# Cross attention with the mask inside the low-part product and ScalarE normalising; a reordered opening and routing seam

**Profile.** How to read it: one execution, slowest core, us unless ns; L and a number is a source line. 1 busy time by engine, 2 the same in 40 slices (tenths; PEclk the granted TensorE clock), 3 DMA queues, 4 the chain that set the end, 5 groups by cost and what they waited for, 6 DMA issues and landing times. The chain is left out here.

```text
span 641.3 us, 11763 instructions
## 1 busy us (share of the span) xinstructions
PE 571.1 (89%) x3683; PEld 502.9 (78%) x3684; DVE 473.5 (74%) x924; ACT 326.9 (51%) x593; POOL 268.4 (42%) x278
## 2 busy tenths in 40 slices
PE   3489999999589999999999999898846999999993
PEld 3368888998377888888888888766745889989993
DVE  4779999996414988888888888497474675685672
ACT  2025544545136887887878788135303452572350
POOL 3524444483103444434444354115404783584311
PEclk9779999999589999999999999999557999999998
DMA  8133331110042232223222210351406482571100
GB/s 246 33 83 83 83 83 33 42 26 1 23 101 51 65 75 59 50 50 86 64 50 51 66 34 1 142 223 68 132 8 215 163 304 73 192 258 44 34 28 2
DMA packets 24122, 54.91 MB, mean 86 GB/s; under 512 B 4856, under 2 KB 9721, under 8 KB 22024
## 3 DMA queue, kind: packets, MB, share of 16 engines
q1 hardware_dynamic: 20328, 46.70, 24.8%
q0 software_dynamic: 2256, 5.55, 3.0%
q10 hardware_dynamic: 1488, 2.05, 1.1%
HBM read 33.28 MB, written 4.87 MB: 59 GB/s over the span
## 5 line engine op out<-in xcount | busy, mean ns | idle before, releaser
L935 POOL TENSOR_SCALAR h_p<-h_p,h_rs 128x1024 f32<-128x1024 f32 x64 | 72.4, 1132 | 116.1 <-DVE h_rs L1030 116.1
L1037 DVE TENSOR_REDUCE h_nmx<-h_psS 128x1 f32<-128x1024 f32 x64 | 78.2, 1221 | 28.4 <-PE h_psS L1116 27.0
L959 ACT CAST h_pTh<-h_psT 128x512 fp32r<-128x512 f32 x128 | 69.3, 590 | 31.3 <-PE h_psT L1074 31.3
L1017 DVE TENSOR_TENSOR h_pTl<-h_psT,h_pTh 128x512 fp32r<-128x512 f32 x128 | 81.5, 678 | 4.5 <-ACT h_pTh L959 4.5
L986 ACT ACTIVATE h_p<-h_psS,h_nmx 128x1024 f32<-128x1024 f32 x64 | 72.3, 1129 | 14.0 <-DVE h_nmx L1037 14.0
L1085 PE MATMUL h_psO<-h_pTh,h_vs 128*128 128x256 f32 x256 | 69.9, 306 | 3.0 <-DVE oT L1025 2.2
L1074 PE MATMUL h_psT<-ident,h_p 128*128 128x128 f32 x512 | 67.5, 273 | 1.4 <-DVE h_pTl L1017 1.2
L1074 PEld LDWEIGHTS h_psT<-ident,h_p 128*128 128x128 f32 x512 | 59.3, 141 | 11.4 <-issue 3.3
L341 POOL TENSOR_TENSOR a_p<-a_p,a_rs 128x616 f32<-128x616 f32 x32 | 39.0, 1220 | 64.6 <-DVE a_rs L445 64.5
L1085 PE MATMUL h_psO<-h_pTl,h_vs 128*128 128x256 f32 x256 | 63.6, 282 | 0.0
L1116 PE MATMUL h_psS<-h_kh,h_qs 128*128 128x512 f32 x128 | 55.9, 437 | 0.0
(11 more groups left out here) (305 smaller groups left out, 1455.3 us busy)
## 6 DMA issues: line engine op xcount, KB each, us to landing
wst<-in_m_w SPq DMA_DIRECT2D x16, 1024.0 KB
bias<-in_m_b SPq DMA_DIRECT2D x8, 640.0 KB, 6.1
h_kh<-h_hi SPq DMA_DIRECT2D x30, 128.0 KB, 2.3
h_kl<-h_lo SPq DMA_DIRECT2D x30, 128.0 KB, 2.3
fw<-in_f_w SPq DMA_DIRECT2D x8, 384.0 KB, 4.1
rows<-x_all SPq DMA_DIRECT2D x4, 518.0 KB, 3.5
a_qs<-a_qhi SPq DMA_DIRECT2D x16, 128.0 KB, 2.3
a_qs<-a_qlo SPq DMA_DIRECT2D x16, 128.0 KB, 2.4
```

The costliest lines, as they stand in the source:

```text
L935: pool.tensor_scalar(pr[:, u % 4], pr[:, u % 4], rs[:, u:u + 1], 0.0, ALU.mult, ALU.add).then_inc(pn_ready, 1)
L959: act.copy(pTh[u // QP % 2][:, hf * HK:(hf + 1) * HK, u % QP * P:(u % QP + 1) * P], psT[hf][:]).then_inc(pT_hi, 1)
L1017: vec.tensor_tensor(pTl[u // QP % 2][part], psT[hf][:], pTh[u // QP % 2][part], ALU.subtract).then_inc(pT_lo, 1)
L1037: vec.tensor_reduce(nmx[:, u:u + 1], psS[u % 2][:], AX.X, ALU.max, negate=True).then_inc(max_ready, 1)
```

**Timings so far.**

| | us |
|---|---|
| median of 3 runs | 638.0 (637.14 to 638.09) |
| the profiled execution | 643.13 |
| its span in the trace | 641.3, granted TensorE clock 0.935 of full |
| busy: PE, PEld, DVE, ACT, POOL | 571.1, 502.9, 473.5, 326.9, 268.4 |

**Reference program.**

```python
x = x + cross_attention(layernorm(x), ctx, ctx, mask, ...)      # 16 heads of 16, 77 context tokens
x = x + head_routed_attention(layernorm(x), ...)                # 4 of 16 heads of 64
x = x + context_mlp(layernorm(x), ctx)                          # gelu(x ctx^T) ctx
x = x + top1_moe(layernorm(x), ...)                             # 8 experts, 256 -> 1024 -> 256

# cross attention
scores = jnp.einsum('bhqd,bhkd->bhqk', Q, K) / scale            # scale = sqrt(16)
scores = jnp.where(mask == 0, -10000000000.0, scores)
attn = jax.nn.softmax(scores, axis=-1)
h = jnp.einsum('bhqk,bhkd->bhqd', attn, V)

# top-1 experts
probs = jax.nn.softmax(x @ w_router, axis=-1)
sel = jnp.argmax(probs, axis=-1)
out = sum over e of (sel == e) * max(probs) * (relu(x @ w1[e] + b1[e]) @ w2[e] + b2[e])
```

**Modification.** Cross attention: the product of `fill` and `drop` is gone. The stacked low-part product gets a query of its own, `qf`, whose other half holds constants (the masked score in three terms), and `kl` holds the mask's value in the rows of that half; two more transfers per pair place the high query into `qf`. The context mask enters the keys (`keep4`) when they are read from PSUM, which VectorE now does; ScalarE makes the masked high keys, VectorE all four low ones, by a head mask that is one throughout the half of the constants (`own4`). The high halves are sent when they are ready, before the low ones. From pair 2 on ScalarE normalises the rows (`shift`, made by GpSimd, as bias), in place of VectorE. Loads, GpSimd's constants and TensorE's value product come in another order ahead of the loop; `gxn` takes over the space of tiles no longer used.

Routing: a token's group comes from rounding, in place of a comparison over 16 x 26 and a sum; the shares' product writes to another bank and waits for `sent_ready` alone; GpSimd fetches three tiles of rows ahead of the boundary (one before) and splits expert 1's weights earlier; ScalarE's casts of expert 1 come earlier and those of expert 2 after the first normalised tiles.

```diff
--- before.py
+++ after.py
...
         sel, v_sb = sb("a_sel", [L, VC * VR]), sb("a_v", [L, B, D])
         vmask, vblk = sb("a_vmask", [VR, VC, HH]), sb("a_vblk", [VR, B, KD, VC, P])
         final = sb("a_final", [P, B * (NT - 2), 6])
         stats, mv = sb("a_stats", [P, 2, B, 6]), sb("a_mv", [P, 2, B, 2])
-        rstd, mhalf = sb("a_rstd", [P, 2, B]), sb("a_mhalf", [P, B])
+        rstd, shift, mhalf = sb("a_rstd", [P, 2, B]), sb("a_shift", [P, 2, B]), sb("a_mhalf", [P, B])
         xn, xnT, hT = sb("a_xn", [P, B, D]), sb("a_xnT", [P, KD, W]), sb("a_hT", [P, KD, W])
         qs = [sb(f"a_qs{i}", [P, 2, KD, W], F32R) for i in range(2)]
+        qf = [sb(f"a_qf{i}", [P, 2, KD, W], F32R) for i in range(2)]
         qhi, qlo = sb("a_qhi", [P, KD, W], F32R), sb("a_qlo", [P, KD, W], F32R)
...
         fw, bias_all = t["fw"], t["g_bias_all"]
         NF = NT - 2
-        gxn = sb("a_gxn", [P, 2 * CH, D])
...
             sp.dma_start(ctxT[:], io["ctxT"]).then_inc(c_in, 16)
             for b in range(B):
                 sp.dma_start(xv[:, b, 0:2, 0:D], io_x[:, b, 0:2, :]).then_inc(x_first, 16)
+            sp.dma_start(wo[:], io["xa_wo"]).then_inc(x_rest, 16)
+            sp.dma_start(bo[:], io["xa_bo"]).then_inc(x_rest, 16)
             for b in range(B):
                 sp.dma_start(xv[:, b, 2:NT, 0:D], io_x[:, b, 2:NT, :]).then_inc(x_rest, 16)
-            sp.dma_start(wo[:], io["xa_wo"]).then_inc(w_in, 16)
-            sp.dma_start(bo[:], io["xa_bo"]).then_inc(w_in, 16)
             sp.dma_start(t["g_wr"][:], io["f_wr"]).then_inc(gate_in, 16)
             sp.dma_start(t["g_br"][:], io["f_br"].to_broadcast([B * H2, H2])).then_inc(gate_in, 16)
...
             for n in range(NT):
-                to = qs[n % 2]
-                sp.wait_ge(q_lo, n + 1)
+                to, filled_to = qs[n % 2], qf[n % 2]
                 if n >= 2:
                     sp.wait_ge(s_ps, U * (n - 1))
-                sp.dma_start(to[low_half, 0].bitcast(F32), qhi[low_half].bitcast(F32)).then_inc(q_in, 16)
-                sp.dma_start(to[high_half, 1].bitcast(F32), qhi[high_half].bitcast(F32)).then_inc(q_in, 16)
+                sp.wait_ge(q_hi, n + 1)
+                for dest in (to, filled_to):
+                    sp.dma_start(dest[low_half, 0].bitcast(F32), qhi[low_half].bitcast(F32)).then_inc(q_in, 16)
+                    sp.dma_start(dest[high_half, 1].bitcast(F32), qhi[high_half].bitcast(F32)).then_inc(q_in, 16)
+                sp.wait_ge(q_lo, n + 1)
                 sp.dma_start(to[high_half, 0].bitcast(F32), qlo[low_half].bitcast(F32)).then_inc(q_in, 16)
                 sp.dma_start(to[low_half, 1].bitcast(F32), qlo[high_half].bitcast(F32)).then_inc(q_in, 16)
...
+            act.dma_start(mask_i[:], io["mask"]).then_inc(x_first, 16)
+            act.dma_start(bk[:], io["xa_bk"]).then_inc(x_first, 16)
             act.dma_start(wk[:], io["xa_wk"]).then_inc(c_in, 16)
-            act.dma_start(mask_i[:], io["mask"]).then_inc(c_in, 16)
-            act.dma_start(bk[:], io["xa_bk"]).then_inc(c_in, 16)
+            act.dma_start(wq[:], io["xa_wq"]).then_inc(w_in, 16)
+            act.dma_start(bq[:], io["xa_bq"]).then_inc(w_in, 16)
             act.dma_start(wv[:], io["xa_wv"]).then_inc(v_in, 16)
             act.dma_start(bv[:], io["xa_bv"]).then_inc(v_in, 16)
             act.wait_ge(warm, 1)
-            act.activation(bk4[:, 0], bk4[:, 0], ACT.Exp).then_inc(warm, 1)
-            act.dma_start(wq[:], io["xa_wq"]).then_inc(w_in, 16)
-            act.dma_start(bq[:], io["xa_bq"]).then_inc(w_in, 16)
+            act.activation(touch[:], touch[:], ACT.Exp)

...


+            def normalise(i, n):
+                upto(act, rstd_ready, i, 4, 2 * n + 2)
+                upto(act, xT_ps, i, 2, n)
+                for b in range(B):
+                    xc = xv[:, b, 2 * i + n, 0:D] if isinstance(i, int) else \
+                        xv[:, b, bass.ds(i * 2 + n, 1), 0:D].rearrange("p a d -> p (a d)")
+                    ins = act.activation(xn[:, b], xc, ACT.Identity, bias=shift[:, n % 2, b:b + 1],
+                                         scale=rstd[:, n % 2, b:b + 1])
+                ins.then_inc(xn_ready, 1)
+
+            def masked_high(m):
+                for g in range(GH):
+                    ins = act.activation(kh[:, m, :, :, g], khT[:, m], ACT.Identity, bias=0.0, scale=heads4[:, g:g + 1])
+                ins.then_inc(kh_ready, 1)
+
+            act.wait_ge(heads_ready, 1)
+            for q in qf:
+                for a, half in enumerate((high_half, low_half)):
+                    act.copy(q[half, a], fill[half].unsqueeze(2).to_broadcast([HP, KD, W]))
             act.wait_ge(keep_ready, 1)
-            act.wait_ge(k_ps, 1)
-            for m in range(KD):
-                for a in range(2):
-                    ins = act.activation(kT[:, m, a], psS[m][:, a, 0:B * L].rearrange("p (b l) -> p b l", b=B),
-                                         ACT.Identity, bias=bk4[:, m, a:a + 1], scale=HD1 ** -0.5)
-            ins.then_inc(k_sb, 1)
+            for a, half in enumerate((high_half, low_half)):
+                ins = act.copy(klT[half, :, a], drop[half].unsqueeze(1).to_broadcast([HP, KD, B, L]))
+            ins.then_inc(warm, 1)
             copy_x(0, 0)
-            act.wait_ge(w_in, 64)
+            act.wait_ge(k_sb, 1)
+            masked_high(0)
+            act.wait_ge(w_in, 32)
             query_high(0, 0)
+            masked_high(1)
             copy_x(0, 1)

...
                     if u == 0 and n + 1 < NT:
                         query_high(i, c + 1)
+                    if u == 2 and n + 2 < NT:
+                        normalise(i, c + 2)
...
                 pool.tensor_tensor(r, r, mhalf[:], ALU.pow).then_inc(rstd_ready, 1)
+                upto(pool, rstd_ready, i, 4, 2 * n + 1)
+                pool.tensor_tensor(shift[:, n % 2], mv[:, n % 2, :, 0], r, ALU.mult).then_inc(rstd_ready, 1)

             pool.memset(mhalf[:], -0.5)
...
                                     pattern=[[HD1, HH]], channel_multiplier=-1))
-            pool.tensor_tensor(heads4[:], heads8[:, 0:GH], heads8[:, GH:HH], ALU.add).then_inc(heads_ready, 1)
+            link(pool.tensor_tensor(heads4[:], heads8[:, 0:GH], heads8[:, GH:HH], ALU.add))
+            link(pool.memset(own4[:], 1.0))
+            for a in range(2):
+                link(pool.tensor_copy(own4[a * HP:(a + 1) * HP, a], heads4[a * HP:(a + 1) * HP]))
+
+            link(pool.memset(fills[:], -1024.0 * 9764864))
+            for above, value in ((1, -1024.0 * 760), (2, -1024.0), (3, 0.0)):
+                link(pool.affine_select(out=fills[:], in_=fills[:], compare_op=ALU.is_gt, fill=value, base=HP + above,
+                                        pattern=[[-HP, 2]], channel_multiplier=-1))
+            for a in range(2):
+                half = slice((1 - a) * HP, (2 - a) * HP)
+                link(pool.tensor_copy(fill[half], fills[half, a:a + 1]))
+            pool.sem_inc(heads_ready, 1)
...
             pool.memset(pr[:, :, HL:], 0.0).then_inc(consts, 1)
-            pool.wait_ge(klT_ready, 1)
+            power(0, 0)
             power(0, 1)
-            for m, a in ((0, 0), (0, 1), (1, 0)):
-                pool.tensor_tensor(kl[:, m, a], klT[:, m, a].unsqueeze(2).to_broadcast([P, B, GH, L]), kmask[:],
-                                   ALU.mult).then_inc(kl_ready, 1)
-            pool.wait_ge(w_in, 64)
+            pool.wait_ge(x_rest, 64)

...
             def variance(i, n):
                 at = i * 2 + n
                 par = n % 2
+                upto(vec, xn_ready, i, 2, n - 1)
                 for b in range(B):
                     ins = vec.bn_stats(stats[:, par, b, :], x_all[:, at + b * NT, 0:D])
                 link(ins, held=keep_ready)
                 for b in range(B):
                     ins = vec.bn_aggr(mv[:, par, b, :], stats[:, par, b, :])
                 link(ins)
+                vec.tensor_scalar(mv[:, par, :, 0], mv[:, par, :, 0], -1.0, None, ALU.mult)
                 vec.tensor_scalar(rstd[:, par, :], mv[:, par, :, 1], EPS, None, ALU.add).then_inc(var_ready, 1)

             def normalise(i, n):
                 at = i * 2 + n
-                upto(vec, rstd_ready, i, 2, n + 1)
+                upto(vec, rstd_ready, i, 4, 2 * n + 1)
                 upto(vec, xT_ps, i, 2, n)
                 for b in range(B):
                     ins = vec.tensor_scalar(xn[:, b], x_all[:, at + b * NT, 0:D], mv[:, n % 2, b, 0:1],
-                                            rstd[:, n % 2, b:b + 1], ALU.subtract, ALU.mult)
+                                            rstd[:, n % 2, b:b + 1], ALU.add, ALU.mult)
...
-            vec.wait_ge(x_first, 32)
+            vec.memset(touch[:], 0.0).then_inc(warm, 1)
+            vec.wait_ge(heads_ready, 1)
+            vec.tensor_scalar(filled[:, 0:1], fill[:], 0.0, None, ALU.is_lt)
+            link(vec.tensor_scalar(filled[:, 1:2], fill[:], 0.0, -4.0, ALU.is_lt, ALU.mult))
```

(159 more changed lines are left out.)

1 line of the change is left out of this document (removed).

**Forecast.** The prediction took opening, attention loop and seam each as serial with what follows, TensorE and VectorE both above 90% busy in the loop. Savings of 4.5 + 6 + 3.5 = 14 gave 624 us, 618 to 631 in 8 of 10 cases.

**After the run.** The edit saved 1.7% of the run time.

| | us |
|---|---|
| before, median of 4 runs | 638.05 (637.14 to 640.92) |
| changed, median of 4 runs | 627.64 (627.51 to 628.19) |
| ratio | 0.9825, 95% interval 0.98 to 0.985 |
| the profiled execution of the changed kernel, its span | 627.66, 625.9 |

The account below looks back on a forecast made before the run.

Parts of the forecast that it names:

- The opening: Start up to the first score product: fewer masking operations before the query's low half, high halves sent early; 4.5 us saved.
- The loop: Cross attention's steady loop: TensorE loses 36 mask products, VectorE the normalisation; 6 us saved over six to eight tiles.
- the rival that put the kernel at 642 us: Attention: ScalarE's normalisation makes TensorE wait in every tile and its masked keys delay the opening; about 642 us, slower 0.04.
- The seam: Between routing and experts: earlier weight split, cheaper ranking, shares' product without a wait, casts moved; 3.5 us saved together.
- the term at the boundary: Block boundary between routing and experts: three row fetches on GpSimd now hold it, no cost given; casts moved behind it save 1.
- the forecast of 2.7 us: Routing ahead of the block boundary: earlier weight split about 1.2 us, ranking 0.5, shares' product without its wait about 1.
- the moved casts: Behind the boundary: two weight casts of 1.99 us no longer precede the first tile's normalisation; 1 us saved.
- the 1.2 us of a VectorE operation stalled beside GpSimd's weight split: Seam: VectorE's 1.50 us operation runs while GpSimd splits weights, neighbours take 0.29; splitting earlier returns about 1.2 us.

**Why the prediction was right in direction and range, and 3.6 us too large.**

The main cause of the 10.4 us is the cross attention: an opening some 6 us shorter and a loop some 5 us shorter. With the attention changed and the routing and experts left as they were, the kernel took 628.85 us, beside 628.56 for the whole change and 638.9 for the kernel before on that chip: the attention's part alone gives 10.0 of 10.3 us.

- The opening was forecast at 4.5 us: fewer masking operations of VectorE ahead of the query's low half, and the high halves sent early. The mechanism is what the trace shows, and the term was too small: the first maximum of the scores came 5.8 to 6.7 us earlier (24.6 and 24.9 us, before 30.7 and 31.3). The low half started at 19.01 us (20.5 was assumed, 23.68 before), and with only two of the transfers left to issue the first score product followed it by 4.1 us, not 5.2. The opening was not put back alone. With both of the loop's loads put back, 6.8 us of the gain remained, the opening's and the seam's together.
- The loop was forecast at 6 us, because both TensorE and VectorE were above 90% busy and both lose work. The term was somewhat too large: from the first to the last maximum it took 105.6 and 106.2 us against 110.2 and 112.1, but up to 1.6 us of this is how much the first pair varies in one and the same kernel; behind the first pair the loop is 4.6 to 5.0 us shorter, and putting both loads back cost 3.6 us of the kernel's time. The reasoning that relieving either engine alone would gain little failed. VectorE set the period: a pair (one token tile of each batch) took 14.73 us before, 14.80 with the mask product gone and VectorE still normalising, 14.00 with VectorE relieved and a product of zeros in the mask product's place, and 13.76 with both. Relieving TensorE alone gave nothing. Relieving VectorE alone gave 0.80 us of 1.04, and then TensorE was busy in all of 55 us; the product's removal was worth the last 0.24. ScalarE took the normalisation with room to spare: TensorE waited 0.7 us for it in 55 us of the changed loop, so the rival that put the kernel at 642 us did not come true.
- The seam was forecast at 3.5 us. Against the kernel with the routing and experts left as they were, it gave 0.3 us in the times and 1.5 in the traces. This is the step that failed, and in it the term at the boundary, where the block ends and all engines meet. Ahead of the boundary the forecast of 2.7 us held: from the first routing operation to the last share 19.0 us with the old routing and 16.0 with the new. The three early row fetches were named as what would hold the boundary, but priced at nothing. GpSimd's drain, the row DRAIN with which an engine's queue closes the block, took 3.5 us behind one fetch and 5.9 behind three, ended 3.0 us after VectorE had finished, and kept every engine: last share to first expert product 7.5 us in place of 4.7, where 1 us less had been forecast from moving two casts behind the first normalisation. With one fetch ahead of the boundary and two behind it the drain was 3.6 us and the way 4.4 us, so the moved casts were worth 0.3 us and not 1. From the first routing operation to the end that kernel took 174.5 us, 3.4 less than with the old seam: nearly the 3.5 that were forecast. The three early fetches thus cost the changed kernel 3.1 us at the boundary and, by its own two traces, returned 1.2 to 1.5 in the expert tiles, 1.6 to 1.9 us net; the return alone is hardly clear of the spread of that stretch. The median of the kernel with one fetch ahead, 625.93 us, points the same way, without its interval being clear of the changed kernel's.
- Within the seam, the 1.2 us of a VectorE operation stalled beside GpSimd's weight split was right: 1.50 us before, 1.76 with the old order put behind the new attention, 0.29 with the split done earlier. VectorE's operation ended 0.14 and 0.16 us after GpSimd's in the two slow cases, with both of its inputs in SBUF. The Trainium skill, SBUF — State Buffer, "SBUF: two separate sides", describes the port pair shared by the two engines as "an **exclusive lock**, not a bandwidth split", which a VectorE operation with two SBUF inputs needs against a GpSimd operation that reads SBUF. Both ends fit that rule: VectorE's operation did not merely run slower, it lasted until GpSimd's was over, as far as GpSimd's recorded ends are exact.

The sum of 4.5, 6 and 3.5 thus became about 6, about 5 and 0.3 to 1.5. That is still somewhat more than the 10.4 us measured; the rest is not settled, because the stages between attention and routing, which the change leaves alone, took 319.6 us in both traces of the changed kernel and 320.3 and 315.7 in those of the kernel before. That the total fell inside the range is in part luck, since an opening sized too small made up for some of what the seam and the loop lacked. The chances fit the range badly: the gain is 1.6% by the medians, and where less than 2% counts as no difference, this is the outcome that was given 0.02, though the stated range reached to 631 us.

Whether GpSimd's drain waits for the rows to land was not tested by a run of its own. The traces speak for it: the drain ended 0.1 to 0.2 us after the landing of the last fetch in six traces, four with one fetch ahead of the boundary and two with three, but 1.9 to 2.6 us after GpSimd had issued it.

**What to carry to other kernels.**

A transfer issued by GpSimd just ahead of a block boundary can be paid for by every engine: read when the drain of each engine ends, and put no more there than lets GpSimd's end before the others. One fetch was free here, three were not. Where two engines are both above 90% busy, the shares don't tell which of them sets the period; putting one load back at a time does. Order work so that no two-input VectorE operation on the critical chain runs beside a long GpSimd operation; that was worth 1.2 to 1.5 us here.

**What the runs showed of the hardware.**

GpSimd's drain took 3.4 to 3.6 us behind one indirect fetch of 128 rows and 5.9 behind three. The second and third fetch occupy the engine for 1.0 us each and start 1.3 us apart, and in the changed kernel the drain's row begins while the first is still being issued. So the wait is better counted from the start of the first fetch to the end of the drain: 3.2 to 3.3 us behind one and 6.7 behind three, thus 1.7 us for each further fetch.

The same context MLP took 53.2 us in one trace of the kernel before, where the granted clock of TensorE over 12 us was 0.68 of 2.4 GHz, and 48.8 us in another, where it was 1.00. It fell to its lower level, 1.2 GHz, in both, only at another point of the stage. These 4.4 us are more than the whole seam was forecast to give.
